# Layer 1 softmax attention: the first half's maxima turned earlier, and its second scores between the rounds of first scores

### Which function is being tuned?

```
scores = jnp.einsum('bqhd,bkhd->bhqk', q, k) * scale
causal = jnp.tril(jnp.ones((S, S), dtype=bool))
scores = jnp.where(causal[None, None], scores, jnp.finfo(scores.dtype).min)
probs = jax.nn.softmax(scores, axis=-1)
attn = jnp.einsum('bhqk,bkhd->bqhd', probs, v).reshape(B, S, NH * HD)
```

### Which lines change?

`mT0` is turned right after the first product (`s0`), its addition to the queries of half 0 moves on VectorE to just behind the readout of `s0`, and the second scores `e0` to `e3` (half 0) are computed between the second and the third round of first scores. Their four exponentials stand ahead of the relu of `moe1(5)` and of `norms1` on ScalarE. `mT1` and `e4` to `e11` stay behind `moe1(5)`. The order of the banks follows.

```diff
-        names += [f"sc{n}" for n in range(4)] + ["s0"] + [f"sc{n}" for n in range(4, 8)]
-        names += [f"sc{n}" for n in range(8, 12)]
+        names += [f"sc{n}" for n in range(4)] + ["s0", "mT0"] + [f"sc{n}" for n in range(4, 8)]
+        names += [f"e{n}" for n in range(4)] + [f"sc{n}" for n in range(8, 12)]
         moe1(5)
-        names += ["mT0", "mT1"]
-        names += [f"e{n}" for n in range(12)]
+        names += ["mT1"] + [f"e{n}" for n in range(4, 12)]
         moe1(6)
...
+                score(0)
+                pe.wait_ge(*emptied("s0"))
+                pe.wait_ge(*read_out("oT11"))
+                for t in range(NT):
+                    for pr in range(NP):
+                        last = mm(bank("s0")[:, t * P:(t + 1) * P], oT[:, pr, t * P:(t + 1) * P], wout0[:, pr, :], start=(pr == 0), stop=(pr == NP - 1))
+                last.then_inc(*fills("s0"))
+                turned_maximum(0)
+                score(1)
+                turned_score(0, 0, 0)
+                score(2)
+                moe1(5)
+                turned_maximum(1)
+                turned_score(1, 0, 1)
+                turned_score(2, 1, 1)
                 moe1(6)
...
-                moe1(5)
-                norms1()
                 for n in range(12):
+                    if n == 4:
+                        moe1(5)
+                        norms1()
                     act.wait_ge(*filled(f"e{n}"))
                     af(pT[:, n, :], bank(f"e{n}"), ACT.Exp, scale=float(HD) ** -0.5).then_inc(*frees(f"e{n}"))
...
                     if n == 3:
                         dve.wait_ge(*filled("s0"))
                         v.tensor_tensor(s0[:, :, :], tok(bank("s0")[:, 0:N]), boutb[:, :].rearrange("p (o d) -> p o d", o=1).to_broadcast([P, NT, D]), ALU.add).then_inc(*frees("s0"))
+                        add_maximum(0)
                 moe1(5)
...
+                add_maximum(1)
                 norms1()
```

More of the change, by code:

```diff
@@ L600, in attention0, with score @@
                 pe.wait_ge(*given("rope_ready"))
-                for part in range(3):
+                def score(part):
                     uses = [f"sc{4 * part + g}" for g in range(NKV)]
@@ L615, in attention0, with turned_maximum @@
                                 last.then_inc(*fills(use))
[L616 to L622, removed]
-                moe1(5)
-                for t in range(NT):
+                def turned_maximum(t):
                     pe.wait_ge(*read_out(f"sc{8 * t + 3}"))
@@ L627, in attention0, with turned_score @@
                     tr(bank(f"mT{t}")[:, 0:P], mneg[:, t, :]).then_inc(*fills(f"mT{t}"))
-                for part, (kt, t) in enumerate(((0, 0), (0, 1), (1, 1))):
+                def turned_score(part, kt, t):
                     pe.wait_ge(*read_out(f"mT{t}"))
@@ L1269, in attention0, with add_maximum @@
                 v.tensor_tensor(qt[:, 0:4, :], rp[:, 0:4, :], rp[:, 4:8, :], ALU.add).then_inc(*signals("rope_ready"))
+                def add_maximum(t):
+                    dve.wait_ge(*filled(f"mT{t}"))
+                    ts = slice(t * P, (t + 1) * P)
+                    for r in range(GR):
+                        ins = v.scalar_tensor_tensor(out=qr[:, r, ts], in0=bank(f"mT{t}")[:, 0:P], scalar=cols[:, 44 + r:45 + r], in1=qr[:, r, ts], op0=ALU.mult, op1=ALU.add)
+                        if r < GR - 1:
+                            ins.then_inc(*signals("dve_chain"))
+                            dve.wait_ge(*chained("dve_chain"))
+                    ins.then_inc(*frees(f"mT{t}"))
                 for n in range(12):
```

### Where does the old version spend its time?

One profiled execution on the slowest core, in us unless ns is written; L12 is line 12 of the kernel. 1 busy time (PEld: TensorE's weight loads), 2 busy tenths in 40 slices (PEclk: granted clock), 3 DMA queues, 4 the chain that ended last, 5 costly groups with the idle time before them and its releaser, 6 DMA issues.

```text
span 2834.2 us, 54269 instructions
## 1 busy us (share of the span) xinstructions
PE 2579.6 (91%) x21120; PEld 1942.4 (69%) x21120; DVE 1508.9 (53%) x3781; ACT 1542.2 (54%) x2721; POOL 76.9 (3%) x40
## 2 busy tenths in 40 slices
PE   4789999999999899999998989899999999999987
PEld 3457757676776767767676676767767777676757
DVE  4355655465554656545466554656545466554533
ACT  1536475474745637475374745637466373745653
POOL 0000000000000000000000000000000000000000
PEclk9789999999999999999999999999999999999989
DMA  4000000100001000010100101001000010001011
GB/s 150 1 32 2 31 34 9 51 7 31 34 24 42 9 24 35 31 34 10 34 24 31 34 24 42 2 31 35 31 34 9 24 34 31 34 17 47 2 62 33
DMA packets 31411, 85.37 MB, mean 30 GB/s; under 512 B 4127, under 2 KB 13351, under 8 KB 30632
## 3 DMA queue, kind: packets, MB, share of 16 engines
q1 hardware_dynamic: 31144, 81.64, 8.4%
HBM read 79.53 MB, written 2.10 MB: 29 GB/s over the span
## 4 chain that ended last, share of the span: by engine, by line
PE 75%; ACT 9%; DVE 9%; issue 5%; SPq 1%; DMA 0%; DVEq 0%; ACTq 0%
PE psum L488 7%; PE psum L495 7%; PE psum L468 4%; PE psum L690 4%; PE psum L550 4%; PE psum L650 3%; PE psum L520 3%; PE psum L475 3%; PE psum L794 2%; PE psum L538 2%; PE psum L741 2%; PE psum L621 2%; PE psum L577 2%; PE psum L558 2%; PE psum L719 2%
## 5 line engine op out<-in xcount | busy, mean ns | idle before, releaser
L894 ACT ACTIVATE gbuf<-psum,cols 128x256 f32<-128x256 f32 x512 | 202.4, 475 | 594.5 <-PE psum L495 578.2
L488 PE MATMUL psum<-x1T_s,ew 128*128 128x256 f32 x1024 | 269.6, 413 | 21.1 <-issue 21.1
L495 PEld LDWEIGHTS psum<-ew,gbuf 128*128 128x128 f32 x2048 | 254.6, 197 | 15.1 <-ACT gbuf L894 8.7
L495 PE MATMUL psum<-ew,gbuf 128*128 128x128 f32 x2048 | 257.7, 280 | 3.7 <-ACT gbuf L894 3.7
L488 PEld LDWEIGHTS psum<-x1T_s,ew 128*128 128x128 f32 x1024 | 200.7, 205 | 86.9 <-issue 61.0
L468 PE MATMUL psum<-hT_s,w13T 128*128 128x256 f32 x1024 | 243.3, 383 | 0.0
L1156 DVE SCALAR_TENSOR_TENSOR acc<-psum,small,acc 128x128 f32<-128x128 f32 x256 | 78.0, 346 | 306.9 <-PE psum L495 306.8
L468 PEld LDWEIGHTS psum<-hT_s,w13T 128*128 128x128 f32 x1024 | 191.4, 192 | 43.7 <-issue 22.0
L880 ACT ACT_TABLE_LOAD x144 | 184.8, 1283 | 2.7
L876 ACT ACT_TABLE_LOAD x128 | 164.2, 1283 | 35.8 <-PE psum L468 34.2
L1131 DVE TENSOR_TENSOR gbuf<-gbuf,psum 128x512 f32<-128x512 f32 x128 | 87.8, 686 | 146.4 <-ACT gbuf L876 146.4
(11 more groups left out here) (212 smaller groups left out, 4799.7 us busy)
## 6 DMA issues: line engine op xcount, KB each, us to landing
ew<-in_ew SPq DMA_DIRECT2D x128, 512.0 KB, 3.7
x<-in_x SPq DMA_DIRECT2D x16, 128.0 KB, 2.2
w13T<-in_w13T SPq DMA_DIRECT2D x1, 2048.0 KB
lqkvg<-in_lqkvg SPq DMA_DIRECT2D x1, 2048.0 KB
out<-y SPq DMA_DIRECT2D x16, 128.0 KB, 1.8
wqkv<-in_wqkv SPq DMA_DIRECT2D x1, 1536.0 KB, 6.4
w2T<-in_w2T SPq DMA_DIRECT2D x1, 1024.0 KB
wrope<-in_wrope SPq DMA_DIRECT2D x1, 640.0 KB, 7.5
```

The lines of the kernel that those rows point to most:

```text
L488: last = mm(bank(f"h{e}{j}")[:, a * N:(a + 1) * N], ew[:, e % EB, c * P:(c + 1) * P], x1T[:, :], start=True, stop=True)
L495: last = mm(bank(f"yy{e - 1}")[:, t * P:(t + 1) * P], r1[:, c, t * P:(t + 1) * P], ew[:, (e - 1) % EB, F1 + c * D:F1 + (c + 1) * D], start ...
L894: ins = af(r1[:, c, :], bank(f"h{e}{j}")[:, a * N:(a + 1) * N], ACT.Relu, bias=cols[:, 8 + 4 * e + c:9 + 4 * e + c])
```

### How long did it take before?

| what | value |
|---|---|
| time, median of 3 | 2838.21 us (2835.88 to 2842.91) |
| profiled execution, time | 2836.0 us |
| its span | 2834.2 us |
| TensorE (PE) busy | 2579.6 us, 91% |
| VectorE (DVE) busy | 1508.9 us, 53% |
| ScalarE (ACT) busy | 1542.2 us, 54% |
| mean granted TensorE clock | 0.941 |
| chain that ended last, by engine | PE 75%, ACT 9%, DVE 9%, issue 5% |

### Did it help?

Faster: a run takes 2.5% less time than it did.

The changed kernel takes 2772.52 us, the median of four runs (2755.3 to 2772.94), against 2837.38 us before. The ratio is 0.9753, with a 95% interval of 0.9713 to 0.9793. Three of the four runs lie between 2772.3 and 2772.9 at a mean granted clock of 0.966 to 0.969; the fourth, 2755.3 us, had 0.974.

A forecast was written before the change was run, and what follows sets the result against it. TensorE was taken to bound the kernel but for gaps of 2.03 and 1.63 us per ABCD step. Savings of 28 us in 14 steps and about 2 us in two others gave 2808 us, range 2772 to 2834.

The forecast's parts named there:

- The first gap stays, near 2.1 us: TensorE's wait for the turned maxima remains near 2.1 us, as the expert's accumulation and four additions still come first.
- The norms end about 0.6 us later: In each ABCD step the norms, ahead of the later exponentials, were to end about 0.6 us later.
- The second gap goes: The later second scores find free banks; the next expert product instead idles 1 to 1.5 us for the first exponential.
- The third round of first scores waits about 0.3 us for banks: VectorE's additions stand ahead of its reductions, so TensorE's third round was to wait about 0.3 us for banks.
- So idle time hardly changes: TensorE's idle time per step was to stay about the same, with 1 to 1.5 us replacing the old second wait.
- Half of the busy time at the low clock is lost, 6 us a step: TensorE, busy for 12 us of the 13.7 us at half clock, was said to lose half, 6 us.
- The slow stretch begins some 2 us later and ends near its old time: Half-clock work after the first wait was to shrink from 12 to about 9 us, saving 1.5 us a step.
- The mean forecast, 2 us a step: Weighted saving per ABCD step, 28 us in 14 steps, with about 2 us more in two steps with stage A.
- up to 6 us where the clock doesn't fall: The case in which TensorE's clock stays up in a step, saving up to 6 us there.
- The rival named in the prediction: Waits around the third round drop the clock 4 us earlier, costing near 1 us a step: 2852 us; slower had chance 0.06.

### Why was the prediction right in direction and wrong in size?

The forecast was 2808 us, 1% faster; the kernel came to 2772.5 us, 2.5% faster.

The main cause of the gain is TensorE's clock, not the idle time that the new order removes. The measures below are means over twelve steps and over one stretch of each, from the first mask of the first scores to the last product with the values. Before, the granted clock fell to 0.5 in this attention in 12 of 12 steps and stayed there for 12.8 us of each; after, it fell in 3 of 12, for 1.7 us on average. The old order, with its idle gaps only filled with throwaway products and nothing moved, went from 2840.8 to 2788.9 us: its clock never fell there, and the attention went from 36.72 to 33.40 us. Of the 4.85 us that a step's attention gained by the change, 2.1 us are the order (33.40 against 31.34 us, both with the clock up throughout) and the other 2.8 us the clock: 29 and 39 us in 14 steps.

Point by point. In the old order TensorE waited twice: 2.03 us for VectorE to add the turned maxima (the first gap), and up to 1.91 us ahead of the ninth second score, for a bank that ScalarE had still to read (the second gap).

- "The first gap stays, near 2.1 us": right, 2.14 us.
- "The norms end about 0.6 us later": right, as far as the exponentials behind them show it. From the start of the first scores the last exponential run begins 21.6 us later, against 20.9 us before.
- The second gap goes, and 1 to 1.5 us of idle time come ahead of the next expert product instead: right, 1.12 us.
- The third round of first scores waits about 0.3 us for banks: wrong and small; TensorE went from e0 to e3 to that round with no idle time.
- "So idle time hardly changes": right as a count, 3.20 us before and 2.98 us after, but it was taken to mean that the order itself gains nothing, and that was wrong. Before, slow work hid part of the wait for the first exponential. With the clock up, the old order would wait about 5.3 us a step, an estimate (33.40 us less the 28.08 us for which the changed one is busy, 31.34 less 3.26), against 3.26 us for the new one. These 2.1 us a step, 29 us in all, stood nowhere in the sum.
- Half of the busy time at the low clock is lost, 6 us a step: right in kind. From 36.72 us to 31.34 us, a step without a fall, is 5.4 us, with 2.1 of them the order; filling the gaps of the old order gave back 3.3 us. The 6 us were too high as a price of the clock alone, since part of that slow work ran where TensorE would otherwise have waited for exponentials: the ninth second score's masks began 21.5 us after the first mask with the slow clock, and 21.7 us after it with the gaps filled and the clock up. The Trainium skill, page "TensorE: Matmul & The Clock Gate", section "Terms", puts the penalty at about the throttled time times (1 - K/N), which is half of it at the half clock; with 12.8 us slow this would be 6.4 us a step, an estimate. The 3.3 us measured are about half of that, and the measurement decides.
- The slow stretch begins some 2 us later and ends near its old time, so that 9 us of slow work are left in place of 12, 1.5 us saved, and this was given nearly all the weight: this is the step that failed. It took a fall as nearly certain because the first gap stays. In 9 of 12 steps there was none. The mean forecast, 2 us a step, was a weight between 1.5 us and "up to 6 us where the clock doesn't fall"; the case that was given the small weight, about one in nine, is the one that mostly came, at 5.4 us. In the 3 steps with a fall it began some 2.5 us later (19.7 against 17.1 us after the first mask), but 6.8 us of slow work were left in place of 9, and 3.3 us were saved in place of 1.5, the order's 2.1 us among them. The whole step gained 4.7 us on average where 2 were forecast, over 14 steps 37 us, about the 35 us by which the time was missed.

Why the fall went away was only half settled. Gap lengths count: with the 2.14 us gap of the changed kernel made 3.32 us long the clock fell in 12 of 12 steps and the kernel took 2826.1 us; with it filled it fell in none and the kernel took 2753.7 us. But length is not all. With three throwaway products of 0.65 us together in another stage, which left both gaps and everything around them as they were, the clock fell in this attention in 9 of 12 steps, and the kernel took 2822.3 us. So with gaps of 2.14 and 1.12 us the moment at which they come decides. Nor is idle time all of it: with only the first half's maxima turned earlier, which left one gap of 2.98 us, the clock fell in 5 of 12 steps when just 0.2 to 0.6 us of that gap had passed, behind 0.30 us of idle time and 2.3 us of products over 12 rows. What part such products play stays open. That the changed kernel's steps repeat a moment at which nothing falls is our reading and not shown: five in a row lasted 163.79 to 163.83 us without a fall, but steps without slow time would be equally long at any moment. The Trainium skill, page "TensorE: Matmul & The Clock Gate", section "What's actually happening", says that the activity monitor behind the gate runs freely and does not restart with the kernel, so that the point at which the clock changes depends on where in its course the products land; this case's runs agree, 2772.5 against 2822.3 us with the same gaps.

This one shift gives a first measure of how much of the 65 us belongs to the change itself. With the steps moved to other moments, and the 10 us of added products taken off (16 times 0.65), the kernel would be at about 2812 us, an estimate: 26 us below the 2838.3 us of the kernel before beside it. That is near the 29 us of the order. It is also near the 28 us forecast for the 14 steps, but not for the reason given, which counted nothing for the order: this nearness is luck. The attention itself kept 3.6 of its 4.85 us (33.08 us), and the rest of the step lost some 2 us of them to more slow time. The other 39 us hang on the moment, as far as one shift can tell; another may give another figure. In the kernel before the falls came 0.2 to 2.1 us behind the first gap, so its twelve steps did not all meet the gap at the same moment, and the gap of 2.03 us brought the clock down in each. Whether the old order too has a moment at which nothing falls was not tried.

The rival named in the prediction, that new waits around the third round bring the clock down ahead of it, did not come: there is no idle time there.

### What carries over to other kernels?

Where a profile shows the clock at half for some us behind a short gap, count that slow time as part of the gap's price, less what it hides of other waits (here 12.8 slow us cost 3.3 us), and forecast two cases, with and without the fall, rather than a mean. Cheap throwaway products into a bank that is about to be overwritten test this in one run, and may stay in the kernel: nine of them in a 2.14 us gap took another 19 us off, from 2772.5 to 2753.7 us. A gain that comes from falls that did not happen may vanish with the next change elsewhere, so test it with a small delay in another stage before building on it.

### What did the runs show of the hardware?

- Short gaps brought TensorE's clock from 1.00 to 0.5. In 12 of 12 steps each it fell behind a gap of 2.03 us (before the next gap began), and in or behind gaps of 2.66, 2.98 and 3.32 us. With a gap of 2.14 us, and one of 1.12 us where the clock stayed up, it fell in 3 of 12 steps of one kernel and in 9 of 12 of another. With gaps of 0.20 and 1.11 us it fell in none of 12.
- Idle time was not all that counted: with 0.30 us of idle time, masks and 2.3 us of products over 12 rows, the clock stayed up until the next gap began and fell 0.2 to 0.6 us into it in 5 of 12 steps, while in other kernels whole gaps of 2.14 us were passed at full clock.
- 0.65 us of work a step in another stage moved the time by 50 us, from 2772.5 to 2822.3 us: 10 us are that work itself, and the rest goes with more time at half clock in that attention (5.4 us against 1.7) and in the rest of the step (8.8 against 3.4).
- An execution of unchanged code can settle on another time at another mean clock: 2755.3 us once at 0.974, 2772.3 to 2772.9 us three times at 0.966 to 0.969. Where in the program the clock differed was not traced.
- Added work made the kernel faster: 21 more products in each step, 52 us less (2840.8 to 2788.9 us).
